# Vector one-hots in bf16 pieces and tile maxima between the dependent block additions of a graph network's second scatter

**Profile.** How to read it: one execution, slowest core, us unless ns; L and a number is a source line. 1 busy time by engine, 2 the same in 40 slices (tenths; PEclk the granted TensorE clock), 3 DMA queues, 4 the chain that set the end, 5 groups by cost and what they waited for, 6 DMA issues and landing times. The chain is left out here.

```text
span 10233.2 us, 150720 instructions
## 1 busy us (share of the span) xinstructions
PE 5615.6 (55%) x40227; PEld 4694.5 (46%) x40228; DVE 6079.7 (59%) x14393; ACT 2108.5 (21%) x4116; POOL 5198.0 (51%) x5010
## 2 busy tenths in 40 slices
PE   2564872333334444376433338667776496677754
PEld 1443771111113444366333328446665494466644
DVE  6669985777775554500344442467776524677756
ACT  0120003555551000000000000333332003333320
POOL 0688776777304777400377750057775000577750
PEclk6555555555555655588755559766666797666667
DMA  4001442222221222254321120754443207544431
GB/s 144 21 23 54 142 122 53 70 70 70 76 66 54 77 77 77 52 153 132 105 51 51 51 52 6 298 200 123 123 123 88 34 0 323 182 124 123 124 84 20
DMA packets 775787, 976.42 MB, mean 95 GB/s; under 512 B 230819, under 2 KB 589788, under 8 KB 749508
## 3 DMA queue, kind: packets, MB, share of 16 engines
q0 software_dynamic: 186880, 336.04, 13.2%
q1 hardware_dynamic: 290422, 415.17, 12.0%
q10 hardware_dynamic: 298318, 223.32, 7.5%
HBM read 639.97 MB, written 329.94 MB: 95 GB/s over the span
## 5 line engine op out<-in xcount | busy, mean ns | idle before, releaser
L1346 POOL DMA_INDIRECT att_ring<-kv_rows,rec_d x1664 | 1718.7, 1033 | 1969.3 <-issue 1153.4
L1792 PE MATMUL sum_o<-sum_ring,sum_hot 128*128 128x129 f32 (+1 forms) x3328 | 776.2, 427 | 1245.7 <-DVE sum_ring L1735 694.1
L824 POOL DMA_INDIRECT rec_s_dram<-scat_s_stage,scat_s_slots x806 | 1031.4, 1280 | 553.1 <-DMA scat_s_slots<-slot_s 311.7
L1792 PEld LDWEIGHTS sum_o<-sum_ring,sum_hot 128*128 128x128 f32 x3328 | 722.3, 329 | 1280.5 <-issue 1280.5
L1666 POOL DMA_INDIRECT sum_ring<-rows,rec_d x832 | 799.1, 960 | 988.1 <-ACTq L1654 722.2
L1666 POOL DMA_INDIRECT sum_ring<-in_x,rec_s x832 | 797.2, 958 | 765.9 <-POOLq L73 500.4
L1488 PE MATMUL att_o<-att_ring,att_hot 128*128 128x144 f32 x3328 | 808.3, 431 | 373.8 <-DVE acc L1389 373.8
L1488 PEld LDWEIGHTS att_o<-att_ring,att_hot 128*128 128x128 f32 x3328 | 751.4, 315 | 409.2 <-issue 225.6
L824 POOL DMA_INDIRECT rec_d_dram<-scat_d_stage,scat_d_slots x806 | 788.3, 978 | 259.5 <-issue 238.4
L1476 PE MATMUL att_q<-att_q_parts,att_hot_t 128*128 x4992 | 672.2, 264 | 232.8 <-issue 157.8
L1389 DVE TENSOR_TENSOR acc<-acc,att_o 128x144 f32 x1664 | 505.4, 304 | 345.4 <-issue 114.7
(11 more groups left out here) (498 smaller groups left out, 11612.0 us busy)
## 6 DMA issues: line engine op xcount, KB each, us to landing
kv_rows<-expkv_out SPq DMA_DIRECT2D x200, 1024.0 KB, 11.2
blocks<-acc ACTq DMA_DIRECT2D x135, 512.0 KB, 3.3
att_row<-row_d SPq DMA_DIRECT2D x208, 256.0 KB
acc<-dst_key ACTq DMA_DIRECT2D x62, 832.0 KB, 6.3
sum_block<-blocks SPq DMA_DIRECT2D x650, 64.0 KB
sum_block<-blocks ACTq DMA_DIRECT2D x600, 64.0 KB
sum_row<-row_s SPq DMA_DIRECT2D x104, 256.0 KB
att_ring<-kv_rows,rec_d POOLq DMA_INDIRECT x1664
```

Of the source, the lines that this page charges most:

```text
L824: pool.indirect_dma_start(records, bass.IndirectOffsetOnAxis(ap=slots[:, k, c:c + 1].bitcast(U32), axis=0), stage[:, k, c, :], None).then_ ...
L1346: pool.indirect_dma_start(ring[:, g % U, c, 0:2 * D], None, table, bass.IndirectOffsetOnAxis(ap=records[:, at, field:field + 1].bitcast(U3 ...
L1792: mm = nc.tensor.matmul(sums(k, c), hot[:, k, c, :], ring[:, k, c, :], start=True, stop=True)
```

**Old kernel.**

| | us |
|---|---|
| median of 3 runs | 10237.93 (10235.07 to 10242.89) |
| the profiled execution's own time | 10235.12 |
| its span in the trace | 10233.2 |
| start of the first and of the last block addition (L907) | 1659.0 and 3085.1 |
| GpSimd busy from 2600 to 2650, 2650 to 2700, 2700 to 2750 | 38.11, 23.38, 0.00 |
| DVE, ACT, PE busy from 1700 to 2600 | 646.27, 496.27, 315.24 |
| TensorE's granted clock from 1700 to 2600 | 0.50 |

**Task.**

```python
def _L0_gnn_ref(inlayer, dual_layer, edge_index, rel_ids, conv_w, conv_b):
    ...
    row_max = jax.ops.segment_max(lrelu, rows, num_segments=N)
    ex = jnp.exp(lrelu - row_max[rows])
    row_sum = jax.ops.segment_sum(ex, rows, num_segments=N)
    ...
def gcn_conv(x, edge_index, W, b, n):
    h = x @ W
    ...
    norm = dinv[row] * dinv[col]
    msg = norm[:, None] * h[row]
    out = jax.ops.segment_sum(msg, col, num_segments=n)
    return out + b
```

**Change tried.** DVE's one-hots are made by one `tensor_scalar` of 128 columns for each chunk or entry, with iota columns in bf16 (`col`, `col_d`) against one f32 scalar for each partition, in place of one `tensor_tensor` over 1,024 f32 elements. These pieces are issued between the block additions: after each addition of a group's first window come one destination piece and one piece of the next group's `hot`, after each of the second window one destination piece and one maximum of the group before. The waits of an addition on the one before it, and of a maximum on the one before it, now stand ahead of the instruction that needs them. TensorE gives a semaphore after the first four squares (`s_half`), on which the first four additions wait. ACT makes the source one-hots one window further ahead (`hot_src(w + 1)`).

```diff
--- before.py
+++ after.py
@@ -857,9 +857,9 @@
         hots = spare.bitcast(BF16)[:, 2 * WG * P:6 * WG * P].rearrange("p (z u j e) -> p z u j e", z=2, u=2, j=WG)
         hot_s, hot_d = hots[:, 0], hots[:, 1]
         gap = ph.sb("gap", [P, WG, P], BF16)
-        col_s, col_d = ph.sb("col_s", [P, P]), ph.sb("col_d", [P, P])
+        col_s, col_d, col = ph.sb("col_s", [P, P]), ph.sb("col_d", [P, P], BF16), ph.sb("col", [P, P], BF16)
         ps_w = ph.ps("w", [P, 2, 512])
-        s_hs, s_hd, s_blk = ([ph.sem(f"{n}{k}") for k in range(2)] for n in ("hs", "hd", "blk"))
+        s_hs, s_hd, s_half, s_blk = ([ph.sem(f"{n}{k}") for k in range(2)] for n in ("hs", "hd", "half", "blk"))
         s_wr = [ph.sem(f"wr{r}") for r in range(4)]
         s_col, s_gap, s_run = ph.sem("col"), ph.sem("gap"), ph.sem("run")
         hot = ph.sb("hot", [P, 2, GC, P], BF16)
@@ -887,31 +887,56 @@
         @block.vector
         def _(dve):
             def one_hot(g, k, n):
-                if later(n):
-                    dve.wait_ge(s_miss[k], n)
-                nc.vector.tensor_tensor(hot[:, k], over(S.iota_row[:], GC), wide(fields[:, bass.ds(g * GC, GC), 1], P),
-                                        ALU.is_equal).then_inc(s_hot[k], 1)
+                def part(c):
+                    if c == 0 and later(n):
+                        dve.wait_ge(s_miss[k], n)
+                    op = nc.vector.tensor_scalar(hot[:, k, c, :], col[:], fields[:, bass.ds(g * GC + c, 1), 1], None, ALU.is_equal)
+                    if c == GC - 1:
+                        op.then_inc(s_hot[k], 1)
+                return part
 
             def hot_dst(w, u, m):
-                if later(m):
-                    dve.wait_ge(s_blk[u], m)
-                nc.vector.tensor_tensor(hot_d[:, u], over(col_d[:], WG), wide(S.win_d[:, bass.ds(w * WG, WG)], P),
-                                        ALU.is_equal).then_inc(s_hd[u], 1)
-
-            def merge(w, u, m, r, i):
-                dve.wait_ge(s_blk[u], m + 1)
+                def part(j):
+                    if j == 0 and later(m):
+                        dve.wait_ge(s_blk[u], m)
+                    op = nc.vector.tensor_scalar(hot_d[:, u, j, :], col_d[:], S.win_d[:, bass.ds(w * WG + j, 1)], None, ALU.is_equal)
+                    if j == WG - 1:
+                        op.then_inc(s_hd[u], 1)
+                return part
+
+            def maxima(g, k, tiles):
+                def part(c):
+                    if c or later(g):
+                        dve.wait_ge(s_up, g * GC + c)
+                    mx = S.mx[:, bass.ds(tiles[c], 1), 0]
+                    nc.vector.tensor_tensor(mx, mx, top[:, k, c:c + 1], ALU.max).then_inc(s_up, 1)
+                return part
+
+            def merge(w, u, m, r, i, between):
+                dve.wait_ge(s_half[u], m + 1)
                 if later(i):
                     dve.wait_ge(s_wr[r], i * 16)
                 for j in range(WG):
+                    if j == WG // 2:
+                        dve.wait_ge(s_blk[u], m + 1)
+                    if j or later(w):
+                        dve.wait_ge(s_run, w * WG + j)
                     kept = run[r][:, j - 1, :] if j else run[r - 1][:, WG - 1, :]
                     nc.vector.scalar_tensor_tensor(out=run[r][:, j, :], in0=kept, scalar=S.win_m[:, bass.ds(w * WG + j, 1)],
                                                    in1=ps_w[:, j // 4, (j % 4) * P:(j % 4 + 1) * P], op0=ALU.mult, op1=ALU.add).then_inc(s_run, 1)
-                    dve.wait_ge(s_run, w * WG + j + 1)
+                    for part in between:
+                        part(j)
+
+            def plain(parts):
+                for part in parts:
+                    for j in range(WG):
+                        part(j)
 
             ch = Chain(dve, s_split)
             nc.vector.memset(S.mx[:], -BIG)
             nc.vector.memset(run[3][:, WG - 1, :], 0.0)
             nc.vector.tensor_copy(col_s[:], S.iota_row[:])
+            nc.vector.tensor_copy(col[:], S.iota_row[:])
             nc.vector.tensor_copy(col_d[:, 0:SPARE], S.iota_row[:, 0:SPARE])
             nc.vector.tensor_scalar(col_d[:, SPARE:P], S.iota_row[:, SPARE:P], -1.0, None, ALU.add).then_inc(s_col, 1)
             dve.wait_ge(s_col, 1)
@@ -919,7 +944,7 @@
             nc.vector.memset(col_d[:, TILE + 1:P], float(4 * N_PAD))
             nc.vector.memset(col_d[:, SPARE:SPARE + 1], float(4 * N_PAD)).then_inc(s_col, 1)
             dve.wait_ge(s_col, 2)
-            hot_dst(0, 0, 0)
+            plain([hot_dst(0, 0, 0)])
 
             ch.link(nc.vector.tensor_copy(S.score_of[:], fields[:, :, 2:3]))
             ch.link(nc.vector.tensor_copy(part[:, :, 0:1], S.score_of[:]))
@@ -927,29 +952,31 @@
             ch.link(nc.vector.tensor_copy(part[:, :, 1:2], rest[:]))
             ch.link(nc.vector.tensor_tensor(rest[:], rest[:], part[:, :, 1:2], ALU.subtract))
             ch.link(nc.vector.tensor_copy(part[:, :, 2:3], rest[:]))
-            one_hot(0, 0, 0)
+            plain([one_hot(0, 0, 0)])
 
             def step(i, first, last, build):
-                tiles = load_tiles(nc, mybir.EngineType.DVE, tile_of, i * 2, 2 * GC)
+                if first:
+                    tiles = [None] * GC + load_tiles(nc, mybir.EngineType.DVE, tile_of, 0, GC)
+                else:
+                    tiles = load_tiles(nc, mybir.EngineType.DVE, tile_of, i * 2 - 1, 2 * GC)
                 for k in range(2):
                     g = i * 2 + k
-                    if not (last and k):
-                        one_hot(g + 1, 1 - k, i + k)
+                    ahead = [] if last and k else [one_hot(g + 1, 1 - k, i + k)]
+                    behind = [] if first and not k else [maxima(g - 1, 1 - k, tiles[k * GC:(k + 1) * GC])]
                     if build:
-                        for u in range(2):
-                            hot_dst(g * 2 + u + 1, 1 - u, g + u)
-                            merge(g * 2 + u, u, g, k * 2 + u, i)
+                        merge(g * 2, 0, g, k * 2, i, [hot_dst(g * 2 + 1, 1, g)] + ahead)
+                        merge(g * 2 + 1, 1, g, k * 2 + 1, i, [hot_dst(g * 2 + 2, 0, g + 1)] + behind)
+                    else:
+                        plain(ahead + behind)
 
                     dve.wait_ge(s_full[k], i + 1)
                     nc.vector.tensor_reduce(top[:, k], ps_m[:, k, :].rearrange("p (c e) -> p c e", e=P), AX_X,
                                             ALU.max).then_inc(s_read[k], 1)
                     dve.wait_ge(s_read[k], i + 1)
-                    for c in range(GC):
-                        mx = S.mx[:, bass.ds(tiles[k * GC + c], 1), 0]
-                        nc.vector.tensor_tensor(mx, mx, top[:, k, c:c + 1], ALU.max).then_inc(s_up, 1)
-                        dve.wait_ge(s_up, g * GC + c + 1)
 
             steps(dve, step)
+            plain([maxima(2 * IT - 1, 1, load_tiles(nc, mybir.EngineType.DVE, tile_of, 2 * IT - 1, GC))])
+            dve.wait_ge(s_up, NCH)
 
         @block.scalar
         def _(act):
@@ -969,6 +996,7 @@
                 act.dma_start(blocks[bass.ds(w * WG, WG), :, :].rearrange("w s d -> s w d"), run[r]).then_inc(s_wr[r], 16)
 
             act.wait_ge(s_col, 2)
+            hot_src(0, 0, 0)
 
             def step(i, first, last, build):
                 for k in range(2):
@@ -982,7 +1010,7 @@
                     if build:
                         for u in range(2):
                             w = i * 4 + k * 2 + u
-                            hot_src(w, u, i * 2 + k)
+                            hot_src(w + 1, 1 - u, i * 2 + k + u)
                             if not (first and not k and not u):
                                 store(w - 1, (k * 2 + u - 1) % 4)
                 if last:
@@ -1014,6 +1042,8 @@
                     for j in range(4):
                         mm = nc.tensor.matmul(ps_w[:, h, j * P:(j + 1) * P], hot_s[:, u, h * 4 + j, :], hot_d[:, u, h * 4 + j, :],
                                               start=True, stop=True)
+                    if h == 0:
+                        mm.then_inc(s_half[u], 1)
                 mm.then_inc(s_blk[u], 1)
 
             def step(i, first, last, build):
```

**After the run.** The kernel now needs 2.6% less time.

| | before | after |
|---|---|---|
| median, us | 10236.5 (10233.59 to 10242.89, 4 runs) | 9965.64 (9961.66 to 9972.31, 4 runs) |
| ratio to before | | 0.9735, 95% interval 0.9718 to 0.9752 |
| span of the profiled execution | 10233.2 | 9970.4 |
| first and last start of a block addition | 1659.0, 3085.1 | 1655.4, 2814.4 |
| a group, over 90 building groups | 15.85 | 12.88 |

The kernel is 271 us faster. The stretch of the block additions is 267 us shorter (1426.1 against 1159.0), so nearly the whole difference lies in the stage of the change. GpSimd is not slowed by it: a scatter call has a median of 958 ns in both traces.

The account below looks back on a forecast made before the run. DVE was taken to bound the building stage: additions, reduction and tile-number loading make 10.2 to 12.0 us a group; at 11.4, 90 groups save 4.4 us each, about 395 us, giving 9,845 us, range 9,785 to 9,980.

Parts of the forecast that it names:

- the sum behind it: Block-building stage: additions 7.8 to 9.6 us, reduction with waits about 1.5, tile-number loading 0.9, making 10.2 to 12.0 a group.
- DVE is the limit in this stage: Block-building stage: DVE's one-hots recur every 15.8 us a group; ACT waits 388.7 us for DVE, GpSimd's scatter ends earlier.
- the cap on the gain: End of the building stage: GpSimd's end, some 60 us away after the saving, was to cap the gain near 440 us.
- the 390 us by which it put the scatter's end ahead of the building's: GpSimd's 806 scatter calls need about 1,030 us, the 90 building groups 1,422, so the scatter ends some 390 us earlier.
- an addition with two pieces takes 0.49 to 0.60 us and sixteen 7.8 to 9.6: DVE's block additions: each with two small pieces behind it takes 0.49 to 0.60 us, 16 of them 7.8 to 9.6.
- The bare addition that it started from: DVE's block additions before the change: eight last 3.78 us, read as 0.47 us each.
- the 0.10 to 0.15 forecast: One small DVE piece: at most 0.08 us of data, with fixed cost 0.10 to 0.15 us occupied.
- a group takes 11.4 us and 395 us are saved: Building stage: at 11.4 us a group, 90 groups save 4.4 us each, about 395 us.
- the loading of tile numbers at the head of an iteration: DVE's register loading: 51.9 us over 57 groups, 0.9 us each, expected to stay.
- The chain that was put at about 11 us from mid-group: ACT and TensorE: `miss`, its matmuls and the next squares follow one another from mid-group, about 11 us.
- The strongest way to be slower: DVE's sequencer: 48 small instructions cost over 0.95 us an addition, group over 17 us, kernel about 10,350; slower had chance 0.03.

**Why the prediction was right in its direction and range, and where its sum was off.**

The main cause of the 271 us is that VectorE (DVE) has something to do while a block addition waits for the one before it. Each of the sixteen additions of a group reads what the one before it wrote, and bare ones start 0.49 us apart; an independent instruction starts 0.26 us after an addition's start. With the same bf16 pieces, moved waits (each ahead of the instruction that needs it), half semaphore (TensorE's, after four of eight squares) and ACT order, but nothing between the additions, the kernel took 10220.4 us, only 18 less than before. With the eight maxima alone put between the additions of the old kernel, and the additions' waits moved, it took 10031.4: 207 us, three quarters of the gain, because an addition with a maximum takes 0.49 us, as a bare one does, and the old row of maxima took 2.28 us a group.

The prediction forecast 9,845 us in 9,785 to 9,980, faster with a chance of 0.95; 9965.6 was measured. The direction held and so did the range, near its upper end. That the range held is in part luck: the sum behind it allowed a group 10.2 to 12.0 us, and 12.88 lies outside that; only the range's upper end, some 85 us above what 12.0 us a group would give, took it in. Step by step:

- That DVE is the limit in this stage, and GpSimd and ACT are not: held. GpSimd's scatter calls kept their median of 958 ns, and its last call starts 151 us before the last addition, so the cap on the gain that it sets was not reached. The forecast's 440 us for this cap does not follow from its own figures (395 saved and 60 left make 455, and the 390 us by which it put the scatter's end ahead of the building's are less than 395): GpSimd stood idle for 500 us between its last scatter call and the next stage before the change, and still for 241 after it. ACT waits 3.9 us a group for DVE, and with its source one-hots put back at their own group the time stayed the same (9972.6 us).
- That an addition with two pieces takes 0.49 to 0.60 us and sixteen 7.8 to 9.6: held, with 0.58 and, for a piece and a maximum, 0.54 to 0.57, about 9.2 us. The bare addition that it started from was read as 0.47 us and is 0.49. A piece occupied 0.16 us, a little over the 0.10 to 0.15 forecast. The type changes little of that: with f32 iota columns a piece occupied 0.19 to 0.20 us and the kernel took 10017.9 us. Eight bf16 pieces in a row last 1.39 us, longer than one wide f32 compare with its 1.22. That 16-bit data from SBUF to SBUF runs faster in a scalar operation is what the Trainium skill says ("VectorE: DVE Perf Modes", Rules for kernel authors); the 0.03 us a piece agrees in direction, but most of a piece's 0.16 us is there with either type.
- That a group takes 11.4 us and 395 us are saved: here the sum failed. A group took 12.88 us and the additions' stretch shrank by 267. With the 9.2 us measured for the additions the forecast's own terms make 11.6; two more make up the rest. The first was left out of the sum: the last destination one-hot of a window now stands behind the eighth addition of the window before, so TensorE's squares start only then, and DVE waits 0.85 us a group (77.0 us over 90 waits) between the two windows. With those pieces moved into the first half of a group's first window the wait between the windows vanished and the kernel took 9920.9 us, 45 less. The second is the loading of tile numbers at the head of an iteration, forecast to stay at 0.9 us a group: the gap there grew from a mean of 1.8 us an iteration (51.9 us over 29) to 2.7 (94.3 over 35), some 0.45 us a group. The load itself went from 1.10 to 1.77 us; with the maxima gone from behind the reduction it now runs while the window's blocks are being stored (the last section has the figures). The same gap at an iteration's second group, which loads nothing, grew from 0.18 to 0.40 us.
- The chain that was put at about 11 us from mid-group (negative numbers, matmuls, next squares): it did not bind in the changed kernel, where DVE waited for TensorE only between the windows. A wait for squares at the head of a group, 0.77 us, was seen only once the wait between the windows had been taken away.
- The strongest way to be slower, small instructions that take the sequencer over 0.95 us an addition: did not come about. The register operations of a piece take 57 to 86 ns and an addition with two pieces 0.58 us.

How the gain divides: 2.30 us a group for the maxima with the moved waits (207 us over 90, some 24 of it the waits'), and only about 0.7 for the one-hots and what else changed, though three wide one-hots, 1.14 us each from their start to the next, left DVE's row. Of these 3.4 us some 1.4 went into the longer additions (eight times 0.09 and eight times 0.08 us) and 0.85 into the wait for squares. Another 0.2 was not there to save: with the maxima alone moved, the one-hot between a group's two windows cost 0.91 us and not 1.14, as it filled an addition's wait already. The remaining 0.2 or so was not traced to one place. With f32 columns the pieces would have brought 14 us (10031.4 less 10017.9) and not 66. ACT's lead brought nothing clear of noise; the half semaphore was in every run of the changed kernel, and what it gives alone was not measured.

**What to carry to other kernels.**

A row of short dependent instructions on one engine holds free slots: put independent small work of the same engine into them one by one, and the smallest first, since a 0.15 us maximum cost nothing there, and two that depend on each other cost 0.2 us more than two independent pieces. When a producer's work is spread over such slots, ask when its last piece is done: another engine that needs it all starts only then, so pieces which someone else waits for belong into the early slots. Compare the pieces of a split instruction with the whole one (here 1.30 us for eight against 1.14) before counting on a cheaper type. And ask what stood behind the work that is taken out of a row: it starts earlier, and may run into a transfer that it had missed before.

**What was not expected of the hardware.**

- Behind an addition, what the next DVE instruction needs decides when it starts: an addition of 0.33 to 0.35 us is followed by an independent piece 0.26 us after its start, by a dependent addition 0.49 us after it. The Trainium skill ("VectorE: DVE Perf Modes", The DRAIN you can't avoid) says that the next instruction waits until the pipeline is empty, that one which is not held starts earlier, and that in a row of eight copies a semaphore after each cost nothing extra. The trace agrees on the earlier start. For rows of short dependent instructions it shows idle time: a dependent addition starts some 0.14 us after the end of the one before it, and with these waits bare the kernel took 10220.4 us, with them filled 9965.6. No run left the semaphores out, so how much of the 0.14 us is theirs is not shown.
- The register load of sixteen tile numbers, one an iteration, has a median of 1.10 us in the kernel before and with the pieces in a row, 1.77 in the changed kernel, 2.06 with the maxima alone between the additions and 2.21 with the destination pieces first in one window. It loads as many numbers in all of them. What differs is how long before it the store of a window's blocks was issued by ACT, 512 KB that land after 3.2 us in the median: 4.0 us before the load in the kernel before and 3.5 with the pieces in a row, so it has landed, but 1.8 in the changed kernel, 1.2 with the maxima alone and 1.1 with the destination pieces first in one window. In these three the load ends 3.2 to 3.5 us after the store's issue, about when the store lands. In the changed kernel's last iterations, which store no blocks, it takes 1.10 us again. So the load seems to be held up by the store; no run kept the two apart on purpose. Over 45 iterations 0.67 us is some 30 us, which belongs to what the forecast missed.

Register loads of tile numbers in the kernel after, 1700 to 2600 us (ns: shortest, median, longest; first and last start):

```profile
L117 DVEq TENSOR_LOAD <-tile_s x35: 1405/1770/1972, 1703.8 to 2584.8; - x35
```

the same, 2815 to 2900 us, where no blocks are stored (the shortest loads eight numbers):

```profile
L117 DVEq TENSOR_LOAD <-tile_s x8: 602/1102/1105, 2816.6 to 2894.6; - x8
```

a store of blocks in the changed kernel, as ACT issues it (the next register load starts at 2222.1):

```profile
2220.38 0.38 ACTq L996 DMA_DIRECT2D blocks<-h  x1
```

and the loads in the kernel before, 1700 to 2600 us:

```profile
L117 DVEq TENSOR_LOAD <-tile_s x28: 1096/1099/1126, 1716.0 to 2578.7; - x28
```
